# An attention and expert kernel: residual stores behind the last loads, the last prefix product ahead of the weight transposes, and one scatter group moved

**Profile.** One profiled execution on the slowest core, in us unless ns is written; L12 is line 12 of the kernel. 1 busy time (PEld: TensorE's weight loads), 2 busy tenths in 40 slices (PEclk: granted clock), 3 DMA queues, 4 the chain that ended last, 5 costly groups with the idle time before them and its releaser, 6 DMA issues.

```text
span 934.5 us, 15730 instructions
## 1 busy us (share of the span) xinstructions
PE 792.4 (85%) x5810; PEld 291.6 (31%) x5810; DVE 748.3 (80%) x1462; ACT 623.2 (67%) x887; POOL 252.8 (27%) x374
## 2 busy tenths in 40 slices
PE   4658999999998999999999998999999898503871
PEld 3424223323322322222322222332233222402751
DVE  3567999999989988899999998889998885530441
ACT  3632688887898888887898996887877677201110
POOL 7123533222111312222441022003000606051463
PEclk9977899999999999999999999999999999656896
DMA  5410225222222102222331231112120506295561
GB/s 155 147 55 23 92 69 201 83 81 75 75 74 75 33 30 66 64 65 75 98 110 51 57 93 38 53 31 75 34 62 28 151 13 167 71 234 183 198 223 44
DMA packets 70589, 82.96 MB, mean 89 GB/s; under 512 B 16133, under 2 KB 58118, under 8 KB 70128
## 3 DMA queue, kind: packets, MB, share of 16 engines
q1 hardware_dynamic: 60224, 58.61, 20.5%
q0 software_dynamic: 7424, 21.88, 7.5%
q10 hardware_dynamic: 2864, 1.45, 0.5%
HBM read 40.15 MB, written 41.71 MB: 88 GB/s over the span
## 4 chain that ended last, share of the span: by engine, by line
PE 66%; DMA 10%; ACT 6%; DVE 6%; issue 5%; POOL 4%; SPq 2%; POOLq 0%; ACTq 0%; DVEq 0%
PE ps L874 23%; PE ps L864 20%; PE ps L852 15%; DVE mx L1364 3%; DMA kst<-in_L_ffn_W 3%; ACT pay_area L1080 2%; DMA a_dram<-acc 2%; ACT probs_area L1143 2%; POOL out_h L702 1%; POOL xd_dram L633 1%; PE ps L1025 1%; PE ps L788 1%; PE ps L749 1%; PE ps L769 1%; DMA probs_area<-in_L_attn_keys 1%
## 5 line engine op out<-in xcount | busy, mean ns | idle before, releaser
L1364 DVE TENSOR_REDUCE mx<-ps 128x1 f32<-128x512 f32 x1024 | 641.2, 683 | 50.0 <-PE ps L852 48.4
L1143 ACT ACTIVATE probs_area<-ps 128x1024 f32<-128x1024 f32 x512 | 498.1, 1028 | 116.2 <-PE ps L864 115.2
L864 PE MATMUL ps<-qst,kst 64*128 64x512 bf16 x2048 | 274.1, 381 | 14.8 <-ACT early L1096 7.5
L874 PE MATMUL ps<-probs_area,vaug 128*32 128x512 f32 x2048 | 274.8, 609 | 1.4 <-ACT acc L1152 1.4
L852 PE MATMUL ps<-kst,qst 64*128 64x512 bf16 x1024 | 233.2, 391 | 19.8 <-DVE mx L1364 18.4
L852 PEld LDWEIGHTS ps<-kst,qst 64*128 64x128 bf16 x1024 | 72.8, 94 | 297.1 <-DVE mx L1364 212.6
L864 PEld LDWEIGHTS ps<-qst,kst 64*128 64x128 bf16 x2048 | 95.3, 95 | 122.6 <-ACT probs_area L1143 20.5
L587 POOL CAST mpc<-nmx 128x16 bf16<-128x16 f32 x32 | 6.3, 197 | 468.1 <-DVE nmx L1371 468.1
L874 PEld LDWEIGHTS ps<-probs_area,vaug 128*32 128x32 f32 x2048 | 40.6, 108 | 66.4 <-issue 64.3
L1244 ACT ACTIVATE vaug<-ps 128x512 f32<-128x512 f32 x16 | 8.8, 595 | 50.2 <-PE ps L1019 50.2
L702 POOL DMA_INDIRECT out_h<-res_area,oidx x32 | 32.0, 1000 | 37.5 <-DVEq L1570 28.2
(11 more groups left out here) (187 smaller groups left out, 528.1 us busy)
## 6 DMA issues: line engine op xcount, KB each, us to landing
qst<-q_dram SPq DMA_DIRECT2D x192, 64.0 KB, 2.3
xd_dram<-pay_area POOLq DMA_DIRECT2D x16, 514.0 KB, 4.9
a_dram<-acc SPq DMA_DIRECT2D x32, 256.0 KB, 4.5
q_dram<-early SPq DMA_DIRECT2D x21, 256.0 KB, 2.2
pay_area<-xd_dram SPq DMA_DIRECT2D x4, 1028.0 KB, 5.6
probs_area<-xd_dram SPq DMA_DIRECT2D x4, 1028.0 KB, 9.1
kst<-k_dram SPq DMA_DIRECT2D x12, 256.0 KB, 3.8
early<-a_dram SPq DMA_DIRECT2D x24, 128.0 KB
```

The costliest lines, as they stand in the source:

```text
L864: mm = pe.matmul(ps[:, b0 + a, :], kst[p0:p0 + 64, r, hj, t * P:(t + 1) * P], qst[p0:p0 + 64, i % 4, r, j, :], start=(r == 0), stop=(r == 1))
L874: mm = pe.matmul(ps[32 * j:32 * j + 32, PV_BANK, :], vaug[:, hg, (t * HG + j) * 32:(t * HG + j) * 32 + 32], probs[:, 2 * (t % RING) + j // ...
L1143: act.activation(probs[:, 2 * (t % RING) + j, :], src, ACT.Exp, scale=SCALE).then_inc(sm["slot_done"], 1)
L1364: dve.tensor_reduce(mx[:, m % 2, col, half:half + 1], ps[:, MAX_BANK + u % NMAX, :], AX.X, ALU.max).then_inc(sm["max_done"], 1)
```

**Old kernel.**

| | us |
|---|---|
| median of three runs | 940.77 |
| lowest, highest | 938.93, 940.85 |
| the profiled execution's time | 936.34 |
| its span | 934.5 |
| TensorE matmul busy | 792.4 (85%) |
| VectorE busy | 748.3 (80%) |
| ScalarE busy | 623.2 (67%) |
| GpSimd busy | 252.8 (27%) |

**Computes.**

```python
h = (U * s @ Vt)[x]                                   # 4096 tokens x 256
q = relu(layernorm(h) @ Wq.T + bq); k = relu(keys @ Wk.T + bk); v = relu(values @ Wv.T + bv)
h = h + softmax(q k / 4) v + layernorm(h)             # per head
y = layernorm(h)
probs = softmax(y @ wg); e = argmax(probs)
loc = tokens of the same expert that stand before it  # a prefix sum over all tokens
out[t] = h[t] + (gate[t] * (y[t] @ W[e].T + b[e]) if loc[t] < 512 else 0)
```

**Patch.** The residual stores of tiles 20-23 move from block 30 to block 29 of SyncE's program, and those of tiles 24-27 from block 31 to behind the load of the expert weights. The prefix product of the last group goes ahead of all weight transposes. The first scatter group moves from block 29 to block 30 of GpSimd's program, five tiles there and three behind the loop, each behind a maximum split. The reciprocal roots of tiles 0-7 and their norming move one block on, and the slots of the first transposes of normed rows with them. The semaphores for scatters and residual stores are divided by group.

```diff
-Y_AT = {(23, 1): 0, (23, 3): 1, (23, 5): 2, (23, 7): 3, (24, 1): 4, (27, 1): 5, ...}
+Y_AT = {(23, 3): 0, (23, 5): 1, (23, 7): 2, (24, 1): 3, (24, 3): 4, (27, 1): 5, ...}
 # SyncE
                 if i == 29:
                     store_acc(28)
                     store_rden(6)
+                    bases(20, 4)
                 if i == 30:
-                    sp.wait_ge(sm["scattered"], 16 * 8)
-                    sp.wait_ge(sm["base_stored"], 16 * 20)
+                    scatter_landed(sp, 0)
+                    sp.wait_ge(sm["base_stored0"], 16 * 20)
                     load_att(6)
                     store_acc(29)
                     load_att_last(28)
-                    bases(20, 4)
                 if i == 31:
                     load_att_last(29)
                     store_acc(30)
                     load_att_last(30)
-                    bases(24, 4)
             store_acc(31)
             load_att_last(31)
             sp.wait_ge(sm["pv_done"], TT * NBLK)
             sp.dma_start(we_load, ...)
-            bases(28, 4)
+            bases(24, 8)
             sp.dma_start(bb, ...)
 # GpSimd
-                if m == 22:
+                if m == 23:
                     norm_tiles(0)
                 if m == 29:
                     add_unit(5)
-                    scatter(0)
+                if m == 30:
+                    scatter(0, slice(0, 5))
+
+            scatter(0, slice(5, 8))
             add_unit(6)
 # TensorE
+            prefix(3, 7).then_inc(sm["pre_ready"], 1)
             pe.wait_ge(sm["we_loaded"], 16)
-            turn_we((0, 1))
-            prefix(3, 7).then_inc(sm["pre_ready"], 1)
-            turn_we((2, 3, 4, 5, 6, 7))
+            turn_we(range(E))
 # VectorE
-                    if m in (23, 26) and v == 4:
-                        roots = root_tiles((23, 26).index(m))
+                    if m in (24, 26) and v == 4:
+                        roots = root_tiles((24, 26).index(m))
```

More of the change, by code:

```diff
@@ L46 @@
 YT.update({n + 10: (2 * n + 16, 2 * n + 17) for n in range(6)})
-Y_AT = {(23, 1): 0, (23, 3): 1, (23, 5): 2, (23, 7): 3, (24, 1): 4, (27, 1): 5, (27, 3): 6, (27, 5): 7, (27, 7): 8, (28, 1): 9}
+Y_AT = {(23, 3): 0, (23, 5): 1, (23, 7): 2, (24, 1): 3, (24, 3): 4, (27, 1): 5, (27, 3): 6, (27, 5): 7, (27, 7): 8, (28, 1): 9}
 Y_AT.update({(31, n + 4): n + 10 for n in range(4)})
@@ L265, in build @@
             att_loaded0 att_loaded1 att_loaded2 att_loaded3 den_inverted num_scaled h2_ready h2_summed hmean_ready hsq_done hrstd_ready
-            y2_ready y2v_ready lg_shifted ex_ready cnt_ready pre_ready sidx_ready scattered base_stored r_chain s_chain
+            y2_ready y2v_ready lg_shifted ex_ready cnt_ready pre_ready sidx_ready scattered0 scattered1 scattered2 scattered3 base_stored0 base_stored1 r_chain s_chain
             tT_ready tT_kept lg_ready x_loaded0 x_loaded1 x_loaded2 x_loaded3 bb_loaded ahead_zeroed order_made
@@ L270, in build, with scatter_landed @@
         sm = {n: sem(n) for n in names}
+        def scatter_landed(eng, b):
+            eng.wait_ge(sm[f"scattered{b}"], 16 * ROUTES[b][1])
         block = ctx.enter_context(nc.Block())
@@ L407, in store_base @@
                     sp.wait_ge(sm["h2_ready"], k + 1)
-                sp.dma_start(out_rows(k), pay_rows(k)[:, 0, H:2 * H]).then_inc(sm["base_stored"], 16)
+                sp.dma_start(out_rows(k), pay_rows(k)[:, 0, H:2 * H]).then_inc(sm["base_stored0" if k < 20 else "base_stored1"], 16)
             def bases(k, n):
@@ L495, in _ @@
             sp.dma_start(we_load, We.rearrange("e (c p) h -> p e c h", p=P)).then_inc(sm["we_loaded"], 16)
-            bases(28, 4)
+            bases(24, 8)
             sp.dma_start(bb, be.rearrange("e h -> (e h)").rearrange("(o n) -> o n", o=1).broadcast_to([P, E * H]).rearrange("p (e h) -> p e h", e=E)
                          ).then_inc(sm["bb_loaded"], 16)
-            sp.wait_ge(sm["scattered"], NBLK * 16)
+            for b in range(len(ROUTES)):
+                scatter_landed(sp, b)
             def load_expert(e):
@@ L504, in load_expert @@
                              ).then_inc(sm[f"x_loaded{e % 4}"], 16)
-            sp.wait_ge(sm["base_stored"], NBLK * 16)
+            sp.wait_ge(sm["base_stored0"], 16 * 20)
+            sp.wait_ge(sm["base_stored1"], 16 * (NBLK - 20))
             for e in range(E):
@@ L628, in norm_tiles, with scatter @@
                                        ALU.add, ALU.mult).then_inc(sm["y2_ready"], 1)
-            def scatter(b):
+            def scatter(b, part=slice(None)):
                 pool.wait_ge(sm["sidx_ready"], b + 1)
-                for k in range(ROUTES[b][0], ROUTES[b][0] + ROUTES[b][1]):
+                for k in range(ROUTES[b][0], ROUTES[b][0] + ROUTES[b][1])[part]:
                     pool.indirect_dma_start(
                         xd_dram, bass.IndirectOffsetOnAxis(ap=sidx[:, k:k + 1], axis=0), pay_rows(k)[:, 0], None,
-                        bounds_check=E * CAP - 1, oob_is_err=False).then_inc(sm["scattered"], 16)
+                        bounds_check=E * CAP - 1, oob_is_err=False).then_inc(sm[f"scattered{b}"], 16)
             split_q(1)
@@ L687, in _ @@
                     add_unit(5)
-                    scatter(0)
+                if m == 30:
+                    scatter(0, slice(0, 5))
+            scatter(0, slice(5, 8))
             add_unit(6)
-            pool.wait_ge(sm["scattered"], 16 * 8)
+            scatter_landed(pool, 0)
             scatter(1)
@@ L696, in _ @@
             scatter(3)
-            pool.wait_ge(sm["base_stored"], 16 * NBLK)
+            pool.wait_ge(sm["base_stored0"], 16 * 20)
+            pool.wait_ge(sm["base_stored1"], 16 * (NBLK - 20))
             for e in range(E):
@@ L1465, in block_dve @@
                         mean_tiles((21, 24).index(m))
-                    if m in (23, 26) and v == 4:
-                        roots = root_tiles((23, 26).index(m))
-                    if m in (23, 26) and 4 <= v < 9:
+                    if m in (24, 26) and v == 4:
+                        roots = root_tiles((24, 26).index(m))
+                    if m in (24, 26) and 4 <= v < 9:
                         next(roots)
@@ L1544, in _ @@
             place(3, ps[:, 7, 0:4 * E].rearrange("p (k e) -> p k e", k=4))
-            dve.wait_ge(sm["scattered"], 16 * NBLK)
+            for b in range(len(ROUTES)):
+                scatter_landed(dve, b)
             dve.wait_ge(sm["bb_loaded"], 16)
```

**After the run.** Faster: a run takes 0.6% less time than it did.

| | before | after |
|---|---|---|
| median, us (16 runs each) | 940.81 | 935.41 |
| lowest, highest | 936.93, 950.35 | 929.87, 943.07 |
| ratio, 95% interval | | 0.994 (0.9913 to 0.9967) |
| the profiled execution's time | 936.34 | 937.95 |
| its span | 934.5 | 936.1 |

The change makes the kernel 0.6% faster, about 5.4 us. The two profiled executions stand the other way round. By the turn of the maximum of block 22, where nothing changed has run yet, the one of after is already 4.15 us late (562.60 against 558.45), in steps at the tops of single blocks. So the traces are compared here by stretches, each counted from an event of its own trace. A turn is VectorE's transposition of one block's row maxima, which ends the search for them.

The account below looks back on a forecast made before the run. It took a scatter stall at block 31's maxima and the tail's last product, waiting for the weight load, as binding. Stall gain and unit 6's delay about cancel; the tail gives 8 to 9 us: 932 us, 8 in 10 between 924 and 939.

Parts of the forecast that it names:

- the wait for the last product: Tail: the last prefix product waits behind two weight transposes, so for the 26.81 us expert weight load, to 845.10.
- scatter data would land 14 us earlier on that path: Tail: with the product first, scatter data lands near 844 instead of 858.04; not all of the 14 us is kept.
- the second path: Tail: residual stores queued on SyncE behind the weight load land about 853, close behind the scatters; now eight instead of four.
- the weight load lands near 838, the stores near 847, the first expert's rows near 855: Forecast times in the tail after the change; the first expert's rows came at 863.6 before.
- the store that stood 21 us in the queue before: Tail: a residual store stood 21 us in SyncE's queue behind the weight load; stores landed about 853.
- the sum of the tail: Tail: weights near 838, stores near 847, first expert's rows near 855 instead of 863.6; 8 to 9 us less.
- The weight load begins 6 to 8 us earlier and lands near 838: SyncE, freed of the stores of 802.77 to 808.18, begins the weight load 6 to 8 us earlier than 818.30.
- The scatters' move: Top of block 31's maxima: the wait behind eight scatters goes, 3 to 5 us; late unit 6 gives back 2 to 4.
- The stall: Top of block 31's maxima: scatter issues until 742.69 delay the maximum search, PE idles 3.05 us; removal gains 3 to 5.
- the later loads of unit 6: Attention: three late scatters push unit 6's loads, begun at 767.74, back some 5 us, giving back 2 to 4 us.

**Why the prediction was right in its outcome, and where its steps failed.**

It forecast 932 us (924 to 939) and a gain of 8 to 9 us; the medians were 935.41 against 940.81 us.

**The main cause of the gain is the move of the residual stores in SyncE's queue, and not the wait for the last product.** Before, SyncE issued residual stores between the attention loads and the last accumulator stores. Four of them, and the two loads behind them, fell in with eight of GpSimd's scatters, and the two loads alone took 12.24 us to issue. So SyncE was behind: the expert weights went out 19.0 us after the last accumulator copy, just ahead of twelve scatters, and took 26.8 us. With the stores moved SyncE waits for that copy, the weights go out 3.5 us after it, and they land in 11.2 us. With the moves of the stores put in alone the kernel took 929.53 us against 940.43, ratio 0.9903 (0.9826 to 0.998). With the product's move put in alone it took 937.79 us, ratio 0.9998 (0.9928 to 1.0069).

**The step "scatter data would land 14 us earlier on that path" was right, and by itself the runs cannot tell its worth from zero.** With the product first and nothing else, the last scatter was issued 15.7 us earlier, and the experts' first load 3 us earlier: the four residual stores, which landed at 854.93, were the second path, as the prediction said. In the changed kernel the weights land at 821.1, and the product's matmuls ran only at 827.8, so it would not be late in its old place either. With the stores moved and the product left behind two weight transposes, the scatters ran on without a gap.

**The step that failed is what the late stores wait for: "the weight load lands near 838, the stores near 847, the first expert's rows near 855".** The prediction took the store that stood 21 us in the queue before for one held by the weight load, and so put the stores' landing 9 us behind the weights. In the changed kernel the weights had landed at 821.1, and the stores landed at 857.4, 36.3 us behind them. SyncE spent from 810.40 to 849.37 on the issue of eight stores of 128 KB, two of them 10 and 9 us long, beside sixteen scatters from GpSimd. In the seven traces with late stores, whether four or eight, the last long issue ended 0.6 to 5.9 us after GpSimd had issued the last scatter that ran beside them. That points to the scatters as what holds the issues; no run takes the scatters away, so it is not shown. With the eight late stores left out the kernel took 921.99 us, ratio 0.9808 (0.9748 to 0.9868), and the first expert's load went out 14 us earlier counted from the last accumulator copy. That is where the rest of the gain from the earlier scatters went.

**That the sum of the tail came out near is luck, as two errors nearly cancel.** Counted from the last accumulator copy (799.33 before, 806.43 after), the forecast had the weights land after 38.7 us and the stores 9 us later. The weights landed after 14.7 us, 24 us sooner, and the stores took 27 us longer than 9. The first expert's rows came 58.9 us after the copy; the forecast's 855 is 55.7 us after it, and in the four kernels with eight late stores this was 54.2 to 58.9 us. So about 3 of the 10 us between 855 and the measured 865.3 are the tail's. Another 4.15 are the lateness that this trace had before anything changed, and 3.5 the missing term below.

**Part of the 14 us can perhaps be had back.** With the stores of tiles 24 to 27 put back in block 31, in the time SyncE spends waiting for the copy, the kernel took 933.07 us against 944.64, ratio 0.9857 (0.9819 to 0.9896). The interval lies below that of the change, 0.9913 to 0.9967, but the two come from different rounds, and the tail, 5.3 us shorter than in the trace of the changed kernel, was only 0.7 us shorter than the shortest with eight late stores. What this run does show is that freeing SyncE did not need that move. It points to the move of tiles 20 to 23, out of the stretch of the eight scatters, as what freed it; that move was not run by itself.

**"The weight load begins 6 to 8 us earlier and lands near 838" was half right.** It began 8.4 us earlier on the traces' clocks and landed 17 us earlier than forecast. The prediction kept its 26.8 us; it took 11.2, since it now runs mostly before the scatters. The Trainium skill, "DMA: Bandwidth & Descriptors", section "Queues, rings and completion order", says that each DMA engine goes round robin, packet by packet, between the queues that have work; the two durations of the same 2 MB (11.2 us mostly alone, 26.8 us with twelve scatters beside it) fit that.

**The scatters' move came out near the forecast.** The stall returned 5.1 us (the last two maximum turns take 41.4 us instead of 46.5), and the later loads of unit 6 took back 4.6 us (PE waits 6.0 us instead of 2.0 for the normed rows, and the last copy comes 38.8 instead of 34.2 us after the last turn). The forecast had 3 to 5 against 2 to 4. With this part undone both numbers went back (45.3 and 34.9 us), and the kernel took 936.20 us, ratio 0.998 (0.9915 to 1.0046), which does not tell it from the changed kernel.

**A term was missing: in the trace the moved roots, with their norming and transposes, cost 3.5 to 4 us.** The prediction said nothing on them. Before, their chain of small operations on VectorE ran while SyncE's late load of the row maxima of block 22 was about to stop PE anyway, so the two delays seem to have overlapped: PE waited only 0.9 us for that load. One block on, PE waits 3.6 us for the load, and the maximum search is slower in the blocks behind. With this part undone PE waited 1.9 us there, and three blocks took 71.3 us instead of 75.0. The kernel then took 938.34 us against 944.64, ratio 0.9912 (0.9879 to 0.9946), so the times do not show the cost. In the traces it is most of what the gain of 5.4 us lacks against the 8 to 9 forecast.

By stretches the two traces give +3.5 (blocks 23 to 25), -5.1 (blocks 30 and 31), +4.6 (to the last copy), -5.4 (to the experts) and -0.1 us (the experts), in sum -2.5 us. The ratio's interval says 3 to 8 us less. The difference is no more than the tail varies from one trace to the next: from the last copy to the experts it took 54.4 to 59.0 us in the four kernels with eight late stores. Of these 4.6 us, 2.3 are the landing of the first expert's load, which took 5.5 to 7.8 us; what makes it and the rest vary stays open.

**What to carry to other kernels.**

Before moving work off the last edge of a chain, look up what ends second, and how long each transfer's issue occupies the queue that issues it. Here the scatters' data could land 14 us earlier, but four residual stores landed only 4.7 us ahead of the old end, and moving the scatters ahead brought nothing that the runs could tell from zero. Put output stores where their queue waits for something else, and outside the stretch where another engine scatters. A small chain of operations that overlaps another delay can be free where it is; moved one block on it can cost its own time and uncover the other delay.

**What the runs showed of the hardware.**

- One issue of a plain 128 KB store took SyncE 0.54 us at best. In a row of four with no scatter near it (from 674.7 in the kernel before) the issues took 0.56, 0.55, 0.89 and 3.12 us, so the fourth is slow without any scatter. Beside GpSimd's scatters the longest took 10 us in the changed kernel, 12.7 before, and 18.2 with the stores of tiles 24 to 27 put back. The issues of residual stores in the kernel before, and of those of the changed kernel from `early` (min/median/max in ns):

```profile
L408 SPq DMA_DIRECT2D out_h<-pay_area x20: 542/663/12678, 500.4 to 840.3; - x20
```

```profile
L412 SPq DMA_DIRECT2D out_h<-early x12: 549/2605/9972, 682.3 to 821.7; - x12
```

  The Trainium skill, "DMA: Bandwidth & Descriptors", section "Issuing engines are not separate DMA queues", says that all issuing engines share the same 16 DMA engines, and that initiating a DMA is usually short beside the transfer. The weight load's 11.2 us mostly alone and 26.8 us beside scatters fit the first. The second did not hold here: eight such issues held SyncE for 39 us.
- The time to landing of the 2 MB weight load was 9.2 to 11.6 us where it was issued 3.5 us after the last copy, and 20.7, 26.8 and 27.4 us where it was issued 0.5 to 3.9 us before the first scatter of group 2.
- Blocks of the attention repeat to 0.02 us from trace to trace, except at a few tops, where a turn is longer by 0.7 to 7 us (block 4 took 19.98 to 26.76 us in the eight traces). The lateness of such tops stays for the rest of the execution, so single executions differ by more than the change moves, and the intervals from 3 rounds, 0.012 to 0.015 wide, cannot tell a ratio of 0.994 from 1.
